# New slots for the side work of a fused decoder layer, and the first two norms' inverse root as a power on GpSimd

## The edit

Side jobs get other slots: the context's projections, similarities and tanh are spread over more slots, the splits of the first six feed-forward weight tiles move from slots 36 to 56 to slots 16 to 36, the top-k steps begin and end earlier, the router of the first half moves up by two or more slots. The store of the first half's combine weights is put behind the loads of round 14 instead of round 13. The root on ScalarE and the reciprocal on VectorE of norms 0 and 1 become an add and a power of -0.5 on GpSimd; norm 0 of the first two sequences is applied on GpSimd instead of ScalarE. At the start GpSimd splits the first value weights earlier, and near the end the root and the reciprocal of the first two sequences' last norm come earlier. The diff, cut to its core:

```diff
-SPLIT_SLOT = {36 + 4 * i: i for i in range(EARLY)}
+SPLIT_SLOT = {16 + 4 * i: i for i in range(EARLY)}
 PE_EXTRA = {
-    (0, "mid"): [("proj", 0)], (1, "end"): [("proj", 1)], (2, "mid"): [("proj", 2)], (3, "end"): [("proj", 3)],
-    (4, "mid"): [("sims", 0)], (6, "mid"): [("sims", 1)], (8, "mid"): [("sims", 2)], (10, "mid"): [("sims", 3)],
-    (30, "mid"): [("adjacency", 0)], (32, "mid"): [("adjacency", 1)], (46, "mid"): [("turn", 0)], (48, "mid"): [("turn", 1)],
-    (50, "mid"): [("route", 0)], (52, "mid"): [("logits", 0)], (54, "mid"): [("onehot", 0)], (56, "mid"): [("cand", 0)],
-    (42, "mid"): [("adjacency", 2)], (58, "mid"): [("adjacency", 3)], (60, "mid"): [("combine", 0)]}
+    (0, "mid"): [("proj", 0)], (1, "end"): [("proj", 1)], (2, "mid"): [("sims", 0)], (5, "end"): [("proj", 2)], (6, "mid"): [("sims", 1)],
+    (9, "end"): [("proj", 3)], (10, "mid"): [("sims", 2)], (13, "end"): [("sims", 3)],
+    (30, "mid"): [("adjacency", 0)], (34, "mid"): [("adjacency", 1)], (42, "mid"): [("adjacency", 2)],
+    (45, "end"): [("turn", 0)], (46, "mid"): [("turn", 1)], (49, "end"): [("route", 0)], (50, "mid"): [("logits", 0)],
+    (53, "end"): [("onehot", 0)], (54, "mid"): [("cand", 0)], (57, "end"): [("adjacency", 3)], (58, "mid"): [("combine", 0)]}
-TOPK_OF_SLOT = {n: 3 + n % 2 for n in range(5, 35)}
-TOPK_OF_SLOT.update({n: 2 + n % 2 for n in range(36, 58)})
+TOPK_OF_SLOT = {n: 3 + n % 2 for n in range(3, 35)}
+TOPK_OF_SLOT.update({n: 2 + n % 2 if n > 35 else 1 for n in range(35, 55)})
 ACT_EXTRA = {
...
-    (38, "mid"): [("root", 0, 0)], (39, "mid"): [("norm", 0, 0)], (40, "mid"): [("norm", 0, 1)],
-    (43, "mid"): [("root", 1, 0)], (44, "mid"): [("norm", 1, 0)],
+    (44, "mid"): [("norm", 1, 0)],
...
-ACT_AFTER = {3: [("root", 0, 1)], 4: [("root", 1, 1)], 5: [("turned_hi", 2), ("turned_hi", 3)], ...
+ACT_AFTER = {5: [("turned_hi", 2), ("turned_hi", 3)], ...
 DVE_EXTRA = {
...
-    (38, "end"): [("inverse", 0, 0), ("shift", 0, 0)], ... (43, "end"): [("inverse", 1, 0), ("shift", 1, 0)], (44, "end"): [("norm", 0)],
-    (46, "mid"): [("turned_lo", 0)], (48, "mid"): [("turned_lo", 1)], (52, "end"): [("top", 0)], (53, "end"): [("choose", 0), ("secondary", 0)],
-    (54, "end"): [("sums", 0)], (55, "end"): [("weights", 0)], (56, "end"): [("best", 0)], (57, "end"): [("take", 0, 0)],
-    (42, "mid"): [("symmetric", 2)], (58, "mid"): [("symmetric", 3)], (58, "end"): [("take", 0, 1)], (59, "end"): [("sum", 0)]}
+    (43, "end"): [("shift", 1, 0)], (44, "end"): [("norm", 0)],
+    (45, "end"): [("turned_lo", 0)], (46, "mid"): [("turned_lo", 1)], (50, "end"): [("top", 0)], (51, "end"): [("choose", 0), ("secondary", 0)],
+    (52, "end"): [("sums", 0)], (53, "end"): [("weights", 0)], (54, "end"): [("best", 0)], (55, "end"): [("take", 0, 0)],
+    (56, "end"): [("take", 0, 1)], (57, "end"): [("sum", 0), ("symmetric", 3)]}
-POOL_AFTER = {7: [("mask", 1)], 8: [("exp", 1)], 9: [("kept", 1)]}
+POOL_EXTRA = {... (37, "end"): [("inverse", 0, 0)], (42, "end"): [("inverse", 1, 0)], (38, "end"): [("norm", 0)], (39, "end"): [("norm", 1)], ...
+POOL_AFTER = {3: [("inverse", 0, 1)], 4: [("inverse", 1, 1)], 7: [("mask", 1)], 8: [("exp", 1)], 9: [("kept", 1)]}
 @block.sync
-                i = q - 9 + RAW_BUFS
+                i = q - 4 + RAW_BUFS
                 if RAW_BUFS <= i < EARLY:
                     load_wf(i)
-                if q == 13:
+                if q == 14:
                     store_combine(0)
                     for n in range(CW_BUFS):
                         load_cw(n)
 @block.gpsimd
+            def norm_first(b):
+                pool.wait_ge(rstd_done[0], 1)
+                for t in (2 * b, 2 * b + 1):
+                    ins = pool.tensor_scalar(xs[:, t, :], xs[:, t, :], mv[:, t, 0:1], rstd[:, t:t + 1], ALU.subtract, ALU.mult)
+                ins.then_inc(normed_pool, 1)
+            def inverse_of(n, c):
+                part = half_tiles(c)
+                pool.wait_ge(mv_done[n], c + 1)
+                powers[0] += 1
+                pool.tensor_scalar(var_eps[:, part], mv[:, part, 1], eps_col[:, 0:1], one[:, 0:1], ALU.add, ALU.mult).then_inc(eps_added, 1)
+                pool.wait_ge(eps_added, powers[0])
+                pool.tensor_tensor(rstd[:, part], var_eps[:, part], minus_half[:, part], ALU.pow).then_inc(rstd_done[n], 1)
             piece_lo("b", 0)
+            piece_lo("v", 0)
             pool.wait_ge(wctx_hi_done, 1)
             minus_hi(wctx_lo[:], wctx_raw[:], wctx_hi[:]).then_inc(wctx_lo_done, 1)
             for c in range(HALVES):
-                pool.wait_ge(*((w_lo_done["a"], 2) if c else (wctx_lo_done, 1)))
+                pool.wait_ge(*((norm_done, 2) if c else (wctx_lo_done, 1)))
...
                 if c == 0:
-                    piece_lo("v", 0)
                     piece_lo("a", 1)
+                    normalise(0)
 @block.scalar
-            def root(n, c):
-                act.wait_ge(mv_done[n], c + 1)
-                act.activation(std[:, half_tiles(c)], mv[:, half_tiles(c), 1], ACT.Sqrt, bias=eps_col[:, 0:1]).then_inc(std_done[n], 1)
+            silu(0)
             z_top(ITEMS // 2 - 2)
-            silu(0)
...
-            hidden_hi(NBLOCKS - 1)
-            for b in range(BATCH):
-                last_root(b)
+            last_root(0)
+            last_root(1)
+            hidden_hi(NBLOCKS - 1)
+            last_root(2)
+            last_root(3)
 @block.vector
-            def inverse_of(n, c):
-                dve.wait_ge(std_done[n], c + 1)
-                dve.reciprocal(rstd[:, half_tiles(c)], std[:, half_tiles(c)]).then_inc(rstd_done[n], 1)
-            last_inverse(0)      # now in DVE_AFTER of block 47
-            last_inverse(1)
 @block.tensor
             turn_probs(ITEMS - 1)
+            hidden(2, 0)
             project_out(ITEMS // 2 - 2)
             weigh_values(ITEMS - 2)
-            hidden(2, 0)
```

More of the change, by code:

```diff
@@ L81 @@
 A_JOBS = [job for n in range(NBLOCKS) for at in ("gate", "up", "down") for job in PE_BLOCK.get((n, at), [])]
-TOPK_OF_SLOT = {n: 3 + n % 2 for n in range(5, 35)}
-TOPK_OF_SLOT.update({n: 2 + n % 2 for n in range(36, 58)})
+TOPK_OF_SLOT = {n: 3 + n % 2 for n in range(3, 35)}
+TOPK_OF_SLOT.update({n: 2 + n % 2 if n > 35 else 1 for n in range(35, 55)})
 ACT_EXTRA = {
[L87 to L90, removed]
-    (38, "mid"): [("root", 0, 0)], (39, "mid"): [("norm", 0, 0)], (40, "mid"): [("norm", 0, 1)],
-    (43, "mid"): [("root", 1, 0)], (44, "mid"): [("norm", 1, 0)],
-    (46, "mid"): [("turned_hi", 0)], (48, "mid"): [("turned_hi", 1)], (50, "end"): [("logits_t", 0)],
-    (52, "mid"): [("logits", 0)], (54, "mid"): [("exp", 0), ("onehot", 0)], (56, "mid"): [("cand", 0)], (60, "mid"): [("combine", 0)]}
+    (0, "mid"): [("proj_hi", 0)], (1, "end"): [("proj_hi", 1)], (2, "mid"): [("sims", 0)], (5, "end"): [("proj_hi", 2)], (6, "mid"): [("sims", 1)],
+    (9, "end"): [("proj_hi", 3)], (10, "mid"): [("sims", 2)], (13, "end"): [("sims", 3)],
+    (4, "mid"): [("tanh", 0)], (8, "mid"): [("tanh", 1)], (12, "mid"): [("tanh", 2)], (14, "mid"): [("tanh", 3)],
+    (17, "end"): [("xt_hi", 1, 0)], (21, "end"): [("xt_hi", 1, 1)],
+    (44, "mid"): [("norm", 1, 0)],
+    (45, "end"): [("turned_hi", 0)], (46, "mid"): [("turned_hi", 1)], (49, "end"): [("logits_t", 0)],
+    (50, "mid"): [("logits", 0)], (52, "mid"): [("exp", 0)], (53, "end"): [("onehot", 0)], (54, "mid"): [("cand", 0)],
+    (58, "mid"): [("combine", 0)]}
@@ L95 @@
 ACT_BEFORE = {4: [("norm", 0, 2), ("norm", 0, 3)], 5: [("norm", 1, 2)], 8: [("exp", 1)]}
-ACT_AFTER = {3: [("root", 0, 1)], 4: [("root", 1, 1)], 5: [("turned_hi", 2), ("turned_hi", 3)], 7: [("logits_t", 1), ("logits", 1)],
+ACT_AFTER = {5: [("turned_hi", 2), ("turned_hi", 3)], 7: [("logits_t", 1), ("logits", 1)],
              8: [("onehot", 1)], 9: [("cand", 1)], 14: [("combine", 1)]}
 DVE_EXTRA = {
-    (0, "mid"): [("proj_lo", 0)], (1, "end"): [("proj_lo", 1)], (2, "mid"): [("proj_lo", 2)], (3, "end"): [("proj_lo", 3)],
-    (13, "end"): [("xt_lo", 1, 0)], (15, "end"): [("xt_lo", 1, 1)],
-    (30, "mid"): [("symmetric", 0)], (32, "mid"): [("symmetric", 1)],
+    (0, "mid"): [("proj_lo", 0)], (1, "end"): [("proj_lo", 1)], (5, "end"): [("proj_lo", 2)], (9, "end"): [("proj_lo", 3)],
+    (17, "end"): [("xt_lo", 1, 0)], (21, "end"): [("xt_lo", 1, 1)],
+    (30, "mid"): [("symmetric", 0)], (34, "mid"): [("symmetric", 1)],
@@ L103 @@
     (35, "start"): [("add", 0), ("add", 1)], (36, "end"): [("stats", 0, 0)], (37, "end"): [("stats", 0, 1), ("moments", 0, 0)],
-    (38, "end"): [("inverse", 0, 0), ("shift", 0, 0)], (40, "end"): [("mix", 0)], (41, "end"): [("mix", 1), ("stats", 1, 0)],
-    (42, "end"): [("stats", 1, 1), ("moments", 1, 0)], (43, "end"): [("inverse", 1, 0), ("shift", 1, 0)], (44, "end"): [("norm", 0)],
-    (46, "mid"): [("turned_lo", 0)], (48, "mid"): [("turned_lo", 1)], (52, "end"): [("top", 0)], (53, "end"): [("choose", 0), ("secondary", 0)],
@@ L107 @@
```

(57 more changed lines are left out.)

## What the kernel has to compute

```python
def attention(x):                       # 16 heads, d_head 128
    q, k, v = x @ W_Q.T, x @ W_K.T, x @ W_V.T
    return sum_heads(softmax(causal(q @ k.T / sqrt(128))) @ v @ W_O.T)
def xattn(h, adj_raw):                  # adj_raw is the normed x
    sim = (h @ Wq.T) @ (h @ Wk.T).T / 16
    A = sigmoid(sim) * (sim >= 76th largest of its row)
    g = sigmoid(gamma_raw)
    return (1 - g) * adj_raw + g * (A + A.T) / 2
def moe(x):                             # 32 experts, d_ff 96
    p = softmax(x @ gate.T); top 8, weights p / sum
    # the lower 4 move to the most similar of the upper 4 where similarity >= 0.5
    return sum_e (silu(x @ Wg[e].T) * (x @ Wu[e].T)) @ Wd[e].T * combine[:, e]
x = layernorm(x + attention(x))         # norm 0
x = layernorm(x + xattn(ctx, x))        # norm 1
x = layernorm(x + moe(x))               # norm 2
```

## Where the time went without the edit

| what | value |
| --- | --- |
| median of 3 runs | 573.04 us (571.15 to 573.6) |
| profiled execution, its own time | 573.65 us |
| its span in the profile | 571.9 us |
| TensorE matmul busy | 530.5 us, 93% |
| VectorE, ScalarE, GpSimd busy | 372.7, 317.8, 319.5 us |
| chain that ended last | PE 61%, DVE 14%, ACT 14%, issue 6%, DMA 2% |
| granted TensorE clock, mean | 0.975 |

### Its profile

One profiled execution on the slowest core, in us unless ns is written; L12 is line 12 of the kernel. 1 busy time (PEld: TensorE's weight loads), 2 busy tenths in 40 slices (PEclk: granted clock), 3 DMA queues, 4 the chain that ended last, 5 costly groups with the idle time before them and its releaser, 6 DMA issues.

```text
span 571.9 us, 10295 instructions
## 1 busy us (share of the span) xinstructions
PE 530.5 (93%) x3384; PEld 473.0 (83%) x3384; DVE 372.7 (65%) x988; ACT 317.8 (56%) x753; POOL 319.5 (56%) x348
## 2 busy tenths in 40 slices
PE   8789999999999999899978779989899999999993
PEld 6679899999999988898867668868688888888883
DVE  2346688888778769776888723868954454544565
ACT  5566767767776786976665435775322323323223
POOL 3755767656665757567665334476724565543324
PEclk9889999999999999899999889999899999999998
DMA  6630211122112221221110051244124423211102
GB/s 183 210 107 29 66 57 48 55 75 66 56 48 57 64 61 53 93 70 58 59 30 2 4 176 38 82 139 122 37 79 122 114 93 124 84 67 63 56 19 74
DMA packets 26294, 43.46 MB, mean 76 GB/s; under 512 B 3905, under 2 KB 10177, under 8 KB 26241
## 3 DMA queue, kind: packets, MB, share of 16 engines
q1 hardware_dynamic: 26240, 42.79, 24.5%
HBM read 41.60 MB, written 1.18 MB: 75 GB/s over the span
## 4 chain that ended last, share of the span: by engine, by line
PE 61%; DVE 14%; ACT 14%; issue 6%; DMA 2%; POOL 1%; SPq 1%; POOLq 0%; ACTq 0%; DVEq 0%
PE bank_f L1076 7%; PE bank_f L1078 7%; PE bank_f L1077 7%; PE bank_s L1076 5%; PE bank_s L1078 5%; PE bank_s L1077 5%; PE bank_a L1076 4%; PE bank_a L1078 4%; PE bank_a L1077 4%; ACT probs L624 3%; PE bank_z L1078 2%; PE bank_z L1077 2%; PE bank_z L1076 2%; PE bank_t L1208 2%; ACT qk_hi L593 2%
## 5 line engine op out<-in xcount | busy, mean ns | idle before, releaser
L495 POOL TENSOR_SCALAR probs_n<-probs,inv_sum,zero 128x128 f32<-128x128 f32 (+1 forms) x128 | 64.2, 512 | 104.8 <-DVE inv_sum L817 104.6
L567 POOL TENSOR_TENSOR silu_c<-silu_g,cw 128x512 f32<-128x512 f32 x48 | 63.2, 1317 | 99.6 <-ACT silu_g L742 64.4
L785 DVE TENSOR_TENSOR h_lo<-h_sb,h_hi 128x512 fp32r<-128x512 f32 x48 | 62.4, 1299 | 79.2 <-ACT h_hi L749 79.0
L624 ACT ACTIVATE probs<-s_neg,row_min 128x128 f32<-128x128 f32 (+1 forms) x128 | 57.2, 448 | 97.8 <-DVE row_min L811 97.7
L479 POOL TENSOR_TENSOR wf_lo<-wf_raw,wf_hi 128x768 fp32r<-128x768 f32 x24 | 49.6, 2067 | 3.2 <-ACT wf_hi L646 3.2
L785 DVE TENSOR_TENSOR qk_lo<-bank_f,qk_hi 128x512 fp32r<-128x512 f32 x64 | 44.2, 690 | 7.1 <-ACT qk_hi L593 7.1
L742 ACT ACTIVATE silu_g<-bank_s 128x512 f32<-128x512 f32 x24 | 14.4, 599 | 58.9 <-PE bank_s L1078 58.9
L1076 PE MATMUL bank_f<-wv_hi,xt_hi 128*128 128x256 f32 x128 | 39.5, 309 | 7.7 <-DVE qk_lo L785 4.3
L1076 PE MATMUL bank_a<-wo_hi,z_hi 128*128 128x256 f32 x128 | 39.2, 306 | 7.0 <-DVE z_lo L785 6.9
L479 POOL TENSOR_TENSOR v_lo<-v_raw,v_hi 128x512 fp32r<-128x512 f32 x32 | 41.4, 1293 | 4.7 <-ACT v_hi L605 4.7
L742 ACT ACTIVATE silu_g<-bank_f 128x512 f32<-128x512 f32 x24 | 14.4, 599 | 51.0 <-PE bank_f L1078 51.0
(11 more groups left out here) (238 smaller groups left out, 1910.5 us busy)
## 6 DMA issues: line engine op xcount, KB each, us to landing
wf_raw<-w_ffn SPq DMA_DIRECT2D x24, 384.0 KB, 3.8
cw<-combine_dram SPq DMA_DIRECT2D x32, 192.0 KB, 2.8
raw_a<-w_qk SPq DMA_DIRECT2D x16, 256.0 KB, 2.7
raw_b<-w_qk SPq DMA_DIRECT2D x16, 256.0 KB, 2.6
raw_v<-w_v SPq DMA_DIRECT2D x16, 256.0 KB, 2.6
raw_o<-w_o SPq DMA_DIRECT2D x32, 128.0 KB, 2.2
cw<-combine_dram SPq DMA_DIRECT2D x32, 128.0 KB, 2.8
cw<-combine_dram SPq DMA_DIRECT2D x32, 64.0 KB, 2.7
```

Source lines behind the costliest of these rows:

```text
L495: pool.tensor_scalar(dst[:, part], probs[:, part], inv_sum[:, j:j + 1], zero[:, 0:1], ALU.mult, ALU.add).then_inc(norm_done, 1)
L567: pool.tensor_tensor(silu_c[n % 2][:], silu_g[n % 2][:], cw[n % CW_BUFS][:], ALU.mult).then_inc(silu_c_done, 1)
L624: act.activation(probs[:, part], s_neg[:, part], ACT.Exp, bias=row_min[:, j:j + 1], scale=-1.0, accum_out=row_sum[:, j:j + 1]).then_inc(ex ...
L785: return dve.tensor_tensor(dst, src, hi.bitcast(F32), ALU.subtract)
```

## Forecast, written ahead of the run

The prediction took TensorE, busy 530.5 of 571.9 us, as the bound, with only its idle time to win. Its terms, 5, 3, 1.5, 1.5, 1.5 and 0.5 us, made 13: 573.0 - 13 = 560 us, range 553 to 568.

## Timing with the edit

Change in run time: -4.5%.

The changed kernel takes 546.37 us (median of 4 runs, 545.54 to 547.5) against 572.1 us (4 runs) for the kernel before: ratio 0.9549, 95% interval 0.9516 to 0.9583, so 26 us or 4.5% less. The profiled execution took 545.68 us, its span is 543.9 us.

What follows compares the result with a forecast made beforehand.

Steps and rivals of the forecast that it cites:

- The step that failed first: Whole kernel: TensorE is the bound, so the change can only win back its idle time, about 41 us.
- The step that failed by most: In the head TensorE waits 3.4 us for wv_lo, which now comes ahead of the context's split: 1.5 us.
- The store behind the last loads: At 320 to 340 us, 6.65 us idle: last output weights' loads go ahead of the combine weights' store, about 5 us.
- Root and norms: Without ScalarE's table loads: about 3 us at 200 to 240 us, 1.5 of 5.3 us idle from 340 to 420.
- The first term: At 200 to 240 us, 4.5 us idle: root's table loads, two norms and early weight splits leave for GpSimd, about 3 us.
- The router: At 280 to 320 us: vector chain started two slots earlier with less top-k beside it, 1.5 of 6.1 us idle.
- The strongest way to a slower kernel: Slots 38 to 44: GpSimd's power and two norms delay its scaling of the probabilities, about 577 us; slower given 0.06.
- the last norms' roots ahead of the last high part: The tail: about 0.5 us, since its last part still follows the last matmuls.

## Review

### Why the direction was right and the size wrong

The prediction was 560 us with a range of 553 to 568; 546.4 was measured, a gain of 26 us in place of 13. It found most of the places, but summed idle time alone, and sized the head at a fifth of what it gave.

**The main cause of the gain.** The changed kernel keeps TensorE fed where it had been waiting: in the head (7.6 us in a run of its own), for the last output weights (5.4), at the roots of the first two norms (5.1) and beside the router (3.0). This pays twice. In the profiles TensorE's idle time falls by 17.5 us (41.4 to 23.9), and its busy time by 10.5 us (530.5 to 520.0) for the same 3384 matmuls, because the waits had been followed by stretches at the lower clock of 1.2 GHz. In the head of that profile, matmuls of 256 columns started 0.21 us apart behind a wait of 3.36 us and 0.12 us apart ahead of it. The mean granted clock went from 0.975 to 0.992, and this holds beyond one pair of profiles: it was 0.970 to 0.983 in the 14 executions of the kernel before timed with the experiments, and 0.992 to 0.995 in the four of the changed kernel. The split of the 28 us into idle time and clock is that of the one pair, and part of its clock share is chance: at a wait of 2.6 us between blocks 12 and 14, which the change leaves as it was, the lower clock cost 1.5 us in the kernel before and did not come in the changed one, though it came, at the same code, in the changed kernel with the weight splits put back. The medians are 26 us apart.

**The step that failed first: the gain equals the idle time won back, and the idle time is all there is to win.** The prediction said that the change "can only win back its idle time". The rows it rested on had the rest: a granted clock of 0.96 from 200 to 240 us and 0.87 from 320 to 340 us. Its sum of 13 us in idle time stands against 17.5 us in the profiles; the clock's share, 10.5 us there, had no term at all.

**The step that failed by most: the head was forecast at 1.5 us; its parts give 7.6 us.** With only GpSimd's order in the head changed (the first value weights and the first probabilities ahead of parts of the context's), the kernel before took 566.9 us in place of 572.6, 5.4 us by the ratio, though the wait for those weights is 3.4 us in the trace. With the projections, similarities and tanh spread over later slots as well it took 564.5 us, 7.6 us less by the ratio; the granted clock from 20 to 60 us was 0.91, 0.96 and 1.00 in the three kernels. The prediction took less than half of the wait without saying why, and gave the spread no term, although TensorE idled 3.2 us from 20 to 60 us in the kernel before, at that clock of 0.91.

**The store behind the last loads was right.** Forecast about 5 us, for taking the store of the combine weights and what follows it from ahead of the last loads of the output weights; the kernel before with this alone took 567.2 us, 5.4 us less. That the size fits is in part luck: the wait for those weights is 4.1 us in the trace, and the granted clock from 320 to 345 us rose from 0.86 to 0.94 beside it, which the forecast did not count. In the trace before, 8 issues of the replicated weights (4.56 us) stood between the store and the load of the output weights that ScalarE, and through it TensorE, waited for.

**Root and norms were right in place and nearly in size.** Forecast 3 us in the slots and 1.5 in the blocks, 4.5 in all. The changed kernel with the root back on ScalarE, the reciprocal on VectorE and the two norms on ScalarE took 551.6 us, 5.1 us more by the ratio. In its profile it is 3.2 us behind in the slots and 3.9 by block 10, so the blocks gave 0.7 and not 1.5; 1.5 us more there come from a stretch of lower clock between blocks 12 and 14, the one named above. The three changes were not run apart. On GpSimd a power on 128x4 took 1.03 us and the add ahead of it 0.35 to 0.78. On ScalarE the root itself took 0.30 us, but it came with a table load of 1.28 us ahead and another back, to the exponential in the slots and to silu in the blocks. The Trainium skill, ScalarE: Activation LUTs, section Table sets: the hidden batching unit, says that exp and sqrt lie in different sets and counts two loads for exp and then sqrt; the trace agrees that they differ, with two loads of 1.28 us around each root. The first term had also counted the moved weight splits, at 0.38 to 0.6 us each and as work that goes to GpSimd in this stretch. The trace has 0.83 us on ScalarE and 1.85 on GpSimd for each, and the change moves both out of it. Putting them back into slots 36 to 56 of the changed kernel left the time at 546.7 us, so there they were worth nothing.

**The router was forecast at 1.5 us; it gives 3.0.** With the router and the top-k steps back in their old slots, one or two later, the changed kernel took 549.5 us. The prediction looked for the gain where the router's chain of vector steps runs. There it costs: the changed kernel is 2.0 us behind that run at slot 60. It gives 5.4 us in the two slots after. There VectorE has less to do (busy 9.4 of the 20 us from 300 to 320, against 12.2 with the router back), and the clock is higher (1.00 against 0.91); which of the two gave how much was not measured.

**The strongest way to a slower kernel did not come.** It had GpSimd's power and norms delay the scaling of the probabilities. The norms took 1.22 to 1.68 us a tile, dearer than on ScalarE (0.59), and GpSimd was busy 34.7 of the 40 us from 180 to 220, where the first power and the norms lie. TensorE waited 0.4 us for the probabilities there, once.

**What stays open.** The parts run alone (the store, 5.4 us; the head with the spread, 7.6) or put back (the root and norms, 5.1; the router and top-k, 3.0) make 21 of 26 us. The rest is not assigned. It can lie in the parts that had no run of their own: the order of the last slots (the third block's gate product and its silu ahead of the last output projection), and the last norms' roots ahead of the last high part (forecast at 0.5 us; the time from the last matmul to the end fell from 8.4 to 7.4 us in the profiles). It can also come of parts working together; no run separates the two.

### What to carry to other kernels

When TensorE bounds a kernel, price a hole as its idle time plus the slower matmuls behind it: read the granted clock beside the idle time, stretch by stretch, and compare the busy time of the same matmuls. The second part comes in some executions and not in others, so look at the mean clock of several before a microsecond or two is put down to a change. A load that an engine needs soon should not stand in an issue queue behind a store that waits for a long chain; look for what is queued behind each wait. One small operation that switches ScalarE's function set costs two table loads (1.28 us each here) in a queue that feeds the other engines, and an engine with room that is slower at the operation can be the cheaper place.

### What the runs showed of the hardware that was not expected

- Behind the same wait, in the same code, the clock falls in one execution and not in another. Behind the head's wait for the first value weights (3.36 and 3.37 us) the matmuls of 256 columns start 0.21 us apart in the profile of the kernel before, and 0.12 us apart in that of the same kernel with the late store alone. Also, 4.5 us idle from 200 to 240 us went with a granted clock of 0.96 in the kernel before and 1.00 with GpSimd's order in the head changed, 238 against 252 matmuls in 40 us.
- GpSimd's elementwise power takes 1.01 to 1.05 us on 128x4 float32, hardly less than the 1.22 us of its subtract and multiply on a whole 128x256 norm tile. Its add on 128x4 takes 0.35 to 0.78 us.
- ScalarE ran on right behind a table load, as the kernel before shows:

```profile
202.79 0.62 ACT L605 ACTIVATE v_hi<-v_raw 128x512 fp32r<-128x512 f32 x1
203.43 1.28 ACT L650 ACT_TABLE_LOAD   x1
204.72 0.30 ACT L650 ACTIVATE std<-mv,eps_col 128x4 f32<-128x4 f32 x1
```

  The Trainium skill, ScalarE: Activation LUTs, section What ACT_TABLE_LOAD costs, gives about 2.66 us for a switch, 1.28 us of load and the rest a drain. Here the load agrees, but from the end of the operation before it (203.41 us) to the start of the root are 1.31 us, so no drain shows.
